# Expert stage of a graph-plus-mixture layer: the combination fused in by an accumulating scatter, the first matrix transposed

## Chip, cores and metric

The kernel runs on one core of a Trainium2 chip (trn2). The metric is device time in microseconds (us), the median of several executions; lower is better. All data are float32 unless said otherwise.

## What is computed

A layer over 6250 nodes of width 512. A graph attention over 100000 edges and a linear attention over all nodes give `x`; then a mixture of experts follows, two of eight experts per node, which is the part that the change touches:

```python
x = x + gnn(xn, edges) + mix(xn)                  # graph stages, left as they are
xf = layernorm(x)
logits = xf @ router_w                            # [6250, 8]
gate_vals, idx = top_k(logits, 2); gates = softmax(gate_vals)
for e in range(8):
    h = relu(xf @ w1[e] + b1[e]) @ w2[e] + b2[e]  # w1 512x256, w2 256x512
    y = layernorm(xf + h) * gamma[e] + beta[e]
    out += sum(where(idx == e, gates, 0)) * y
return x + out
```

## The kernel before, in words

The kernel is one program of consecutive blocks. Each block holds one instruction stream for each engine (TensorE `pe`, VectorE `dve`, ScalarE `act`, GpSimd `pool`, and SyncE `sp`, which only issues DMAs); the streams meet at the end of each block, and inside it only semaphores order them. Each stream is executed strictly in its written order, and a wait holds everything behind it on that engine. Nodes are worked in 49 tiles of 128 rows (`NT`), padded to 6272 (`NP`).

The stages that matter here are these.

- **Graph stages** (up to about 3167 us). The last one writes, per node tile, `x2` (the residual stream) to `x2_rows` (L895) and its layer norm `xf` to `xf_rows` (L899), both in DRAM.
- **Routing block** (L1233 to L1353, about 3167 to 3271 us). VectorE finds the two best experts of each node and the gates (`gates`, L1302), counts nodes per expert, and gives every (node, pick) pair a slot in a list that is sorted by expert and padded, per expert, to whole tiles of 128 slots: `ST` = 105 tiles at most. `token_of` (128 x 128 int32, one column per slot tile) names the node of each slot and is ready last (L1353); `expert_of` names the expert of each slot tile; `slot_of` names the two slots of each node. Meanwhile GpSimd's queue loads all expert weights into SBUF (L1247): `w1` and `w2` of 4 MB each, and `b2`, `gamma`, `beta` of 2 MB each, repeated over the partitions.
- **Expert block** (L1356 to L1510, about 3271 to 3901 us), one pass per slot tile, 105 in all. GpSimd copies the tile's column of `token_of` to `idx2` (L1391) and gathers the 128 rows of `xf_rows` (`xs`, L1393, an indirect DMA). TensorE turns the tile by four transposes (L1451, `turn`), ScalarE copies it out (`xsT`, L1423), TensorE forms the hidden layer (L1459, moving operand `w1`, 256 columns, eight instructions since float32 takes two each) and adds `b1` by a one-row matmul (L1461), ScalarE applies ReLU (L1428), TensorE turns the hidden tile (L1471), ScalarE copies it (L1436), TensorE multiplies by `w2` (L1479). Beside that GpSimd adds `b2` to the gathered rows (`z0`, L1400, shown as `z<-xs,b`), VectorE adds that to the product (`z`, L1504), takes mean and variance (L1506, L1508), GpSimd forms the inverse deviation (`zsd`, L1412 and L1414, shown as `zsd<-`), and VectorE normalizes (L1494) and applies `gamma` (L1496) and `beta` (L1499). SyncE writes the result to `y_rows` (L1379).
- **Combination block** (L1512 to L1556, about 3901 us to the end), one pass per node tile, 49 in all. SyncE loads `x2` (L1525), GpSimd copies two slot columns (L1531) and gathers the node's two rows of `y_rows` (`ya`, `yb`, L1534), VectorE forms `x2 + gate0 * ya + gate1 * yb` (L1542, L1546), and ScalarE's queue writes `out` (L1554).

Loops are hand-pipelined. `lagged(eng, n, depth, ...)` yields, for step tau, the tiles tau, tau-1, tau-2 and so on (`now`, `back`, `back2` ...), so that one step of an engine's stream works on several tiles in turn. `hold` is a wait followed by an increment of a semaphore of the engine's own.

Of the kernel before, what the change touches and what calls it, by code (L numbers as in the profile page):

```python
# [63 lines left out]
def const_layout():  # L64
# [6 lines left out]
        "node_id": np.arange(NT)[None, :] * P + np.arange(P)[:, None],  # L71
# [70 lines left out]
def gps_layer(nc, a, out):  # L142
# [8 lines left out]
    x2_rows = dram("x2_rows", [NP, D])  # L151
    res_rows = dram("res_rows", [NP, D])
    xf_rows = dram("xf_rows", [NP, D])
    y_rows = dram("y_rows", [ST * P, D])

    with ExitStack() as whole:
# [677 lines left out]
        with ExitStack() as ag:  # L834
# [38 lines left out]
            with nc.Block() as block:  # L873
                @block.sync
                def _(sp):
# [9 lines left out]
                    for now, back, _, _, back4, back5 in lagged(sp, NT, 5):  # L885
# [6 lines left out]
                        if back4:  # L892
                            t, s, i = back4
                            sp.wait_ge(x2_ready, t + 3)
                            sp.dma_start(x2_rows[ds(t * P, P), :], x2[s][:]).then_inc(x2_out[s], 16)  # L895
                        if back5:
                            t, s, i = back5
                            sp.wait_ge(xf_ready, t + 3)
                            sp.dma_start(xf_rows[ds(t * P, P), :], xf[s][:]).then_inc(xf_out[s], 16)  # L899
# [309 lines left out]
        with ExitStack() as ex:  # L1209
            w1 = sb(ex, "w1", [P, NE, KC, F])  # L1210
            w2 = sb(ex, "w2", [P, NE, FC, D])
            b1 = sb(ex, "b1", [1, NE, F])
# [3 lines left out]
            gates = sb(ex, "gates", [P, 2, NT])  # L1216
            slot_of = sb(ex, "slot_of", [P, 2, NT], I32)
# [5 lines left out]
            with ExitStack() as ro:  # L1223
# [12 lines left out]
                zero16 = sb(ro, "zero16", [P, P], BF16)  # L1236
                ahead_ps, count_ps, token_ps = psum(ro, "ahead_ps"), psum(ro, "count_ps"), psum(ro, "token_ps")
                r_step, dif_ready, exp_ready, picks_ready, picks_counted, hot_ready, hot_used, zero_ready, tokens_done = (
                    sem("r_" + n) for n in ("step", "dif_ready", "exp_ready", "picks_ready", "picks_counted", "hot_ready", "hot_used",
                                            "zero_ready", "tokens_done"))  # L1240
                with nc.Block() as block:
                    @block.gpsimd
                    def _(pool):
                        nc.gpsimd.memset(zero16[:], 0.0).then_inc(zero_ready, 1)
                        for dst, src in ((w1[:], a["w1"]), (w2[:], a["w2"]), (b1[:], a["b1"]), (b2[:], a["b2"].partition_broadcast(P)),
                                         (gamma[:], a["gamma"].partition_broadcast(P)), (beta[:], a["beta"].partition_broadcast(P))):
                            nc.gpsimd.dma_start(dst, src).then_inc(weights_in, 16)  # L1247
# [23 lines left out]
                    def _(dve):  # L1271
# [30 lines left out]
                        step(V.tensor_tensor(gates[:, 1, :], dif[:, 1, :], gates[:, 0, :], ALU.mult))  # L1302

# [28 lines left out]
                        step(V.tensor_copy(slot_of[:], slot_f[:]))  # L1332

# [12 lines left out]
                        with dve.Fori(0, NT) as t:  # L1346
                            for k in (0, 1):
                                dve.wait_ge(hot_used, 2 * t + k + 1)
                                V.tensor_scalar(hot_hi[k][:], C["iota_row"], hi[:, k, ds(t, 1)], None, ALU.is_equal)
                                V.tensor_scalar(hot_lo[k][:], C["iota_row"], lo[:, k, ds(t, 1)], C["node_id"][:, ds(t, 1)],  # L1350
                                                ALU.is_equal, ALU.mult).then_inc(hot_ready, 1)
                        dve.wait_ge(tokens_done, 1)
                        step(V.tensor_copy(token_of[:], token_ps[:, 0:P]))  # L1353


            with ExitStack() as ep:  # L1356
                two = lambda name, shape, dt=F32: [sb(ep, f"{name}{s}", shape, dt) for s in (0, 1)]
                rows, rowsT, hid, hidT = two("xs", [P, D]), two("xsT", [P, D]), two("hid", [P, F]), two("hidT", [P, F])
                z0, z, zn, zg, y = two("z0", [P, D]), two("z", [P, D]), two("zn", [P, D]), two("zg", [P, D]), two("y", [P, D])
                idx2, zbn, zmv, zsd = two("idx2", [P, 1], I32), two("zbn", [P, 6]), two("zmv", [P, 2]), two("zsd", [P, 2])  # L1360
                T_ps, hT_ps = psum(ep, "xT_ps"), psum(ep, "hT_ps")
                hid_ps, o_ps = ([psum(ep, f"{n}{s}") for s in (0, 1)] for n in ("hid_ps", "o_ps"))
                rows_in, y_out = ([sem(f"{n}{s}") for s in (0, 1)] for n in ("xs_in", "y_out"))
                (idx_copied, T_done, T_ready, hid_done, hid_ready, hT_done, hT_ready, o_done, z0_ready, z_ready, zbn_ready, zmv_ready,
                 zvar_ready, zsd_ready, zn_ready, y_ready) = (sem("e_" + n) for n in (
                     "idx_copied", "T_done", "T_ready", "hid_done", "hid_ready", "hT_done", "hT_ready", "o_done", "z0_ready", "z_ready",
                     "zbn_ready", "zmv_ready", "zvar_ready", "zsd_ready", "zn_ready", "y_ready"))

                def expert(eng, t):
                    return eng.value_load(expert_of[:, ds(t, 1)], min_val=0, max_val=NE - 1)  # L1370

                with nc.Block() as block:
                    @block.sync
                    def _(sp):
                        for s in (0, 1):
                            sp.sem_inc(y_out[s], 16)
                        for t, s, i in tiles(sp, ST):
                            sp.wait_ge(y_ready, t + 1)
                            sp.dma_start(y_rows[ds(t * P, P), :], y[s][:]).then_inc(y_out[s], 16)  # L1379
                        sp.wait_ge(y_out[0], 16 * (ST // 2 + 2))  # L1380
                        sp.wait_ge(y_out[1], 16 * (ST // 2 + 1))

                    @block.gpsimd
                    def _(pool):
                        pool.wait_ge(weights_in, 16 * 6)

                        def gather(t, s):

                            hold(pool, T_done, t + 1)
                            hold(pool, z0_ready, t + 1)  # L1390
                            nc.gpsimd.tensor_copy(idx2[s][:], token_of[:, ds(t, 1)]).then_inc(idx_copied, 1)  # L1391
                            hold(pool, idx_copied, t + 1)
                            nc.gpsimd.indirect_dma_start(rows[s][:], None, xf_rows, bass.IndirectOffsetOnAxis(ap=idx2[s][:, 0:1], axis=0)).then_inc(rows_in[s], 16)  # L1393

                        def base(t, s, i):

                            e = expert(pool, t)
                            pool.wait_ge(rows_in[s], 16 * i + 16)
                            pool.wait_ge(z_ready, t + 1)
                            nc.gpsimd.tensor_tensor(z0[s][:], rows[s][:], b2[:, ds(e, 1), :].rearrange("p o d -> p (o d)"), ALU.add).then_inc(z0_ready, 1)  # L1400

                        pool.sem_inc(z0_ready, 2)
                        gather(0, 0)
                        gather(1, 1)
                        base(0, 0, 0)
                        gather(2, 0)
                        for t, s, i in tiles(pool, ST):
                            if not isinstance(t, int):
                                base(t + 1, 1 - s, i + s)
                                gather(t + 3, 1 - s)  # L1410
                            pool.wait_ge(zmv_ready, t + 1)
                            nc.gpsimd.tensor_tensor(zsd[s][:, 0:1], zmv[s][:, 1:2], C["ffn_eps"], ALU.add).then_inc(zvar_ready, 1)  # L1412
                            pool.wait_ge(zvar_ready, t + 1)
                            nc.gpsimd.tensor_tensor(zsd[s][:, 1:2], zsd[s][:, 0:1], C["minus_half"], ALU.pow).then_inc(zsd_ready, 1)  # L1414
                        pool.wait_ge(rows_in[0], 16 * (ST // 2 + 2))
                        pool.wait_ge(rows_in[1], 16 * (ST // 2 + 1))

                    @block.scalar
                    def _(act):
                        def turned(t, s):  # L1420
                            act.wait_ge(T_done, t + 3)
                            act.wait_ge(hid_done, t + 1)
                            nc.scalar.copy(rowsT[s][:], T_ps[:]).then_inc(T_ready, 1)  # L1423

                        def relu(t, s):
                            act.wait_ge(hid_done, t + 3)
                            act.wait_ge(hT_done, t + 1)
                            nc.scalar.activation(hid[s][:], hid_ps[s][:, 0:F], ACT.Relu).then_inc(hid_ready, 1)  # L1428

                        turned(0, 0)  # L1430
                        turned(1, 1)
                        relu(0, 0)
                        for t, s, i in tiles(act, ST):
                            act.wait_ge(hT_done, t + 3)
                            act.wait_ge(o_done, t + 1)
                            nc.scalar.copy(hidT[s][:], hT_ps[:, 0:F]).then_inc(hT_ready, 1)  # L1436
                            if not isinstance(t, int):
                                relu(t + 1, 1 - s)
                                turned(t + 2, s)

                    @block.tensor
                    def _(pe):
                        pe.wait_ge(weights_in, 16 * 6)
                        for one in (T_done, hid_done, hT_done, o_done):
                            pe.sem_inc(one, 2)
# [148 lines left out]
```

## Time and profile before

| | us |
|---|---|
| median of 3 runs | 4126.14 (4113.64 to 4151.09) |
| the profiled execution, its own time | 4131.03 |
| its span in the trace | 4128.9 |

The span is cut, by the first and last instructions of each block, into graph stages (0 to 3167), routing (3167 to 3271), experts (3271 to 3901) and combination (3901 to 4128.9). The profiled execution's own time is 2.1 us above its span, and 4.9 us above the median.

### The profile page before, as it was taken

To read this page: it belongs to the slowest core of one execution; us is meant where nothing else is said; L and a number is where in the kernel's file an instruction comes from. 1 tells how busy PE (TensorE), PEld (TensorE's weight loads), DVE (VectorE), ACT (ScalarE), POOL (GpSimd) and SP (SyncE) were. 2 spreads that over 40 slices of the span, in tenths; PEclk is the share of its full clock that TensorE was granted. 3 is DMA by queue.
4 is the path that set the end of the run, shared out by engine and by line. 5 is a ranking of instruction groups with operands and counts; after the bars stand their busy time and mean duration, and the time that the engine had idled before them with its cause. 6 is when DMAs were issued, how large, how long until landed. Compare 5 with 4: busy or idle time off the path is not lost. (4 is left out here: it accounts for less than half of the span.)

```text
span 4128.9 us, 72656 instructions
## 1 busy us (share of the span) xinstructions
PE 3078.6 (75%) x12688; PEld 1681.2 (41%) x12689; DVE 2343.0 (57%) x5390; ACT 1300.9 (32%) x3592; POOL 1821.6 (44%) x2090
## 2 busy tenths in 40 slices
PE   5899999999366767766777777767775899999600
PEld 5755566666222222222333333333333555555300
DVE  4477887776633444444445445454546577777633
ACT  2455211111034444343444434434342022222100
POOL 2255212222155555544445544434442166666554
PEclk9999999999688888888889988888887599999855
DMA  4255101111155555545455544444446022222377
GB/s 154 79 164 163 52 25 38 43 46 51 44 153 159 148 149 157 154 143 153 141 158 177 161 151 144 150 140 142 151 146 231 30 90 92 92 92 91 110 237 220
DMA packets 210473, 518.38 MB, mean 126 GB/s; under 512 B 32241, under 2 KB 44900, under 8 KB 209159
## 3 DMA queue, kind: packets, MB, share of 16 engines
q0 software_dynamic: 93472, 318.59, 25.9%
q1 hardware_dynamic: 109911, 186.56, 14.2%
q10 hardware_dynamic: 7056, 12.85, 0.8%
q8 instruction: 12, 0.20, 0.0%
q14 instruction: 22, 0.18, 0.0%
HBM read 425.86 MB, written 92.02 MB: 125 GB/s over the span
## 5 line engine op out<-in xcount | busy, mean ns | idle before, releaser
L1046 PE MATMUL acc_ps<-rows,W 128*128 128x512 f32 x1908 | 1097.2, 708 | 564.0 <-DVE W L1150 350.6
L929 POOL DMA_INDIRECT rows<-h_rows,idx x954 | 940.4, 986 | 1028.2 <-PE acc_ps L1046 668.9
L1046 PEld LDWEIGHTS acc_ps<-rows,W 128*128 128x128 f32 x1908 | 384.6, 222 | 1250.7 <-issue 1081.3
L1144 DVE TENSOR_TENSOR e_top<-e_pos,e_neg 128x384 f32<-128x384 f32 x318 | 169.6, 557 | 500.9 <-ACT e_neg L971 233.8
L970 ACT ACTIVATE e_pos<-pqb,es_col 128x128 f32<-128x128 f32 x954 | 373.1, 391 | 238.2 <-DVE e_top L1144 167.6
L971 ACT ACTIVATE e_neg<-pqb,es_col 128x128 f32<-128x128 f32 x954 | 368.6, 386 | 32.3 <-issue 32.1
L960 ACT COPY idx<-src_col 128x2 int32 x477 | 82.2, 188 | 855.3 <-SPq L911 436.5
L1150 DVE SCALAR_TENSOR_TENSOR W<-window,dst_col,e_top 128x128 f32<-128x128 f32 x954 | 280.2, 346 | 104.6 <-PE acc_ps L1046 89.3
L689 DVE TENSOR_SCALAR masked<-p_window,dst_col,hi_col 128x128 f32<-128x128 f32 x954 | 260.4, 343 | 43.3 <-DVE p_window L681 41.6
L1459 PE MATMUL hid_ps<-w,xsT 128*128 x840 | 212.3, 396 | 56.3 <-ACT xsT L1423 56.0
L667 POOL MEMSET top<- 128x768 f32 x48 | 35.4, 737 | 485.6 <-DVE folded L697 485.6
L1479 PE MATMUL o_ps<-w,hidT 128*128 x420 | 210.1, 623 | 0.8 <-ACT hidT L1436 0.8
L1459 PEld LDWEIGHTS hid_ps<-w,xsT 128*128 128x128 f32 x840 | 153.1, 192 | 97.8 <-issue 80.6
L481 POOL TENSOR_SCALAR hot<-lo_row,cst 128x1024 bf16<-128x1024 bf16 x51 | 144.9, 2841 | 107.9 <-PE row_ps L512 100.8
L777 PEld LDWEIGHTS q_ps<-pxnT,wqkv 128*128 128x128 f32 x1568 | 182.8, 192 | 23.4 <-issue 23.4
L768 PE MATMUL k_ps<-wqkv,pxnT 128*128 128x512 f32 x392 | 183.3, 611 | 0.0
L777 PE MATMUL q_ps<-pxnT,wqkv 128*128 128x128 f32 x1568 | 183.0, 275 | 0.0
L522 PE MATMUL h_ps<-wg,hxnT 128*128 128x512 f32 x392 | 182.8, 610 | 0.0
L1075 PE MATMUL a_y_ps<-fold_w,qd 128*128 128x512 f32 x392 | 176.7, 593 | 0.0
L772 PE MATMUL v_ps<-wqkv,pxnT 128*128 128x512 f32 x392 | 176.2, 592 | 0.0
L1400 POOL TENSOR_TENSOR z<-xs,b 128x512 f32<-128x512 f32 x105 | 155.2, 1478 | 36.5 <-issue 33.8
L1154 DVE TENSOR_TENSOR w_sum<-w_sum,W 128x768 f32<-128x768 f32 x159 | 152.6, 960 | 20.1 <-issue 0.8
(256 smaller groups left out, 4686.5 us busy)
## 6 DMA issues: line engine op xcount, KB each, us to landing
y_rows<-y SPq DMA_DIRECT2D x105, 256.0 KB, 2.0
lo_row<-src_lo SPq DMA_DIRECT2D x102, 256.0 KB, 3.2
rows<-h_rows,idx POOLq DMA_INDIRECT x954
xb<-in_x SPq DMA_DIRECT2D x49, 256.0 KB, 2.6
h_rows<-hb SPq DMA_DIRECT2D x49, 256.0 KB, 2.0
fold_w<-in_x SPq DMA_DIRECT2D x49, 256.0 KB, 2.6
res_rows<-fold_w SPq DMA_DIRECT2D x49, 256.0 KB, 2.0
a_own<-h_rows SPq DMA_DIRECT2D x49, 256.0 KB
```

Source lines behind the costliest of these rows:

```text
L522: last = nc.tensor.matmul(h_ps[s][:], hT[s][:, c, :], wg[:, c, :], start=(c == 0), stop=(c == KC - 1))
L689: put = nc.vector.tensor_scalar(masked[:, j, :], window[:], dst_col[:, ds(at_tile + j, 1)], hi_col[:, ds(at_tile + j, 1)], ALU.is_equal, A ...
L768: last = nc.tensor.matmul(k_ps[:], xnT[s][:, c, :], wqkv[:, c, D:2 * D], start=(c == 0), stop=(c == KC - 1))
L777: last = nc.tensor.matmul(q_ps[:, j * P:(j + 1) * P], wqkv[:, c, j * P:(j + 1) * P], xnT[s][:, c, :], start=(c == 0), stop=(c == KC - 1))
L929: nc.gpsimd.indirect_dma_start(G[j][:], None, h_rows, bass.IndirectOffsetOnAxis(ap=idx[:, j:j + 1], axis=0)).then_inc(row_in[j], 16)
L970: nc.scalar.activation(e_pos[:, half, j, :], pqb[s][:, 0, :], ACT.Exp, bias=es_col[:, ds(at_tile + (half * HT + j), 1)])
L971: last = nc.scalar.activation(e_neg[:, half, j, :], pqb[s][:, 1, :], ACT.Exp, bias=es2_col[:, ds(at_tile + (half * HT + j), 1)])
L1046: nc.tensor.matmul(acc_ps[s][:], W[:, j, :], G[j][:], start=False, stop=False, skip_group_check=True).then_inc(row_used, 1)
L1075: last = nc.tensor.matmul(y_ps[:], qd[s][:, c, :], fold_w[:, c, :], start=(c == 0), stop=(c == KC - 1))
L1150: nc.vector.scalar_tensor_tensor(W[:, j, :], window[:], dst_col[:, ds(at_tile + j, 1)], e_top[:, half, j % HT, :], ALU.is_equal, ALU.min). ...
L1459: nc.tensor.matmul(hid_ps[s][:, 0:F], rowsT[s][:, c * P:(c + 1) * P], w1[:, ds(e, 1), c, :].rearrange("p o f -> p (o f)"), start=(c == 0), ...
L1479: last = nc.tensor.matmul(o_ps[s][:], hidT[s][:, f * P:(f + 1) * P], w2[:, ds(e, 1), f, :].rearrange("p o d -> p (o d)"), start=(f == 0), ...
```

## The change

The combination block is gone. In its place each slot tile is weighted by its gate and added to its rows of `out` by an indirect DMA with addition (a scatter that accumulates); the graph stage now writes `x2` straight to `out`. Both picks of a node are in different slot tiles, and each scatter waits until the one before it has landed.

- **Constants and tables.** `node_id` becomes `node_no` (one higher), so that empty slots, which hold 0, can be told; they are pointed at 128 rows past the end (`nobody`), one per partition. `xf_rows` gets these 128 rows and 8 more columns, the weight of the node under each expert; `out` gets 128 rows too.
- **Routing.** Three VectorE operations form `weight` (128 x 49 x 8); SyncE writes it in one DMA into the last 8 columns of `xf_rows`, 6272 pieces of 32 bytes, and zeros into the extra rows; `slot_of` is gone; two more small steps end the stage. `w1` is no longer loaded here (5 loads in place of 6).
- **Expert block.** The gathered rows have 520 columns, in a ring of 4. The index columns are copied by SyncE's DMAs (`idx_get` for the gather, `idx_add` for the scatter, rings of 4) and no longer by GpSimd. `w1` of the tile's expert (512 KB) is loaded for every slot tile, into a ring of 2. The first product is formed transposed (stationary `w1`, moving `rowsT`, 128 columns, 16 instructions), so that the hidden tile needs no turning and no second copy, and `b1` is the bias of ScalarE's ReLU. ScalarE does the normalization (`zn`) with scale and bias that VectorE prepares (`zrn`, with the gate multiplied in). GpSimd still adds `b2` to the gathered rows (`xb`) and forms `zsd`, and issues the scatter.

The streams of SyncE and GpSimd in the expert block, and the order of the others:

```python
# SyncE
for now, _, back2, _, _ in lagged(sp, ST, 4, 1, R4):
    if now:
        t, b, i = now
        if not isinstance(t, int) or t >= R4:
            sp.wait_ge(rows_in[b], 16 * i)
        sp.dma_start(idx_get[b][:], token_of[:, ds(t, 1)]).then_inc(get_in[b], 16)
        (e,) = experts(sp, t, 1)
        sp.wait_ge(hid_done, t + 1)
        sp.dma_start(w1[b % 2][:], a["w1"][:, ds(e, 1), :, :].rearrange("p o c f -> p (o c) f")).then_inc(w1_in[b % 2], 16)
    if back2:
        t, b, i = back2
        s, i2 = halves(b, i)
        if not isinstance(t, int) or t >= R4:
            sp.wait_ge(y_out[s], 16 * i2 - 16)
        sp.dma_start(idx_add[b][:], token_of[:, ds(t, 1)]).then_inc(add_in[b], 16)
# GpSimd
for now, _, back2, _, back4, _, back6 in lagged(pool, ST, 6, 1, R4):
    if now:
        t, b, i = now
        hold(pool, get_in[b], 16 * i + 16)
        hold(pool, z0_ready, t + 1)
        nc.gpsimd.indirect_dma_start(rows[b][:], None, xf_rows, bass.IndirectOffsetOnAxis(ap=idx_get[b][:, 0:1], axis=0)).then_inc(rows_in[b], 16)
    if back2:
        t, b, i = back2
        s = b % 2
        (e,) = experts(pool, t, 1)
        hold(pool, rows_in[b], 16 * i + 16)
        hold(pool, z0_ready, t - 1 + R4)
        nc.gpsimd.tensor_tensor(xb[s][:], rows[b][:, 0:D], b2[:, ds(e, 1), :].rearrange("p o d -> p (o d)"), ALU.add).then_inc(xb_ready, 1)
    if back4:
        t, b, i = back4
        s = b % 2
        pool.wait_ge(zmv_ready, t + 1)
        pool.wait_ge(zrn_ready, t + 1)
        nc.gpsimd.tensor_tensor(zsd[s][:, 0:1], zmv[s][:, 1:2], C["ffn_eps"], ALU.add).then_inc(zvar_ready, 1)
        pool.wait_ge(zvar_ready, t + 1)
        nc.gpsimd.tensor_tensor(zsd[s][:, 1:2], zsd[s][:, 0:1], C["minus_half"], ALU.pow).then_inc(zsd_ready, 1)
    if back6:
        t, b, i = back6
        s, i2 = halves(b, i)
        if not isinstance(t, int) or t > 0:
            hold(pool, y_out[1 - s], 16 * i2 + 16 * s)
        hold(pool, add_in[b], 16 * i + 16)
        hold(pool, y_ready, t + 3)
        nc.gpsimd.indirect_dma_start(out, bass.IndirectOffsetOnAxis(ap=idx_add[b][:, 0:1], axis=0), y[s][:], None,
                                     compute_op=ALU.add).then_inc(y_out[s], 16)
# halves(s, i) returns s % 2, 2 * i + s // 2: for tile t, its parity and t // 2
# TensorE, step tau:  turn(tau); hidden(tau-1) after w1_in; product with w2 (tau-2)
# ScalarE, step tau:  copy xsT(tau); two ReLUs with bias (tau-1); zn(tau-3) = z * zrn0 + zrn1
# VectorE, step tau:  zrn(tau-3), two operations of 128x1, after zsd(tau-3);
#                     gate(tau-2), two of 128x1; z(tau-2) = o_ps + xb;
#                     zn * gamma (tau-4); y(tau-4) = beta * gate + that, after y_out of tile tau-6;
#                     mean and variance (tau-2)
```

The routing's new operations:

```diff
+sp.wait_ge(weight_ready, 1)
+sp.dma_start(xf_rows[0:NP, D:D + NE].rearrange("(t p) e -> p t e", p=P), weight[:]).then_inc(kept, 16)
+sp.wait_ge(kept, 48)
...
+V.tensor_tensor(spare[:], pick[:, 0], every_expert(gates[:, 0, :]), ALU.mult)
+step(V.tensor_tensor(weight[:], pick[:, 1], every_expert(gates[:, 1, :]), ALU.mult))
+V.tensor_tensor(weight[:], weight[:], spare[:], ALU.add).then_inc(weight_ready, 1)
...
-step(V.tensor_copy(slot_of[:], slot_f[:]))
...
-step(V.tensor_copy(token_of[:], token_ps[:, 0:P]))
+step(V.tensor_scalar(unlisted[:], token_ps[:, 0:P], 0.0, C["nobody"], ALU.is_equal, ALU.mult))
+step(V.scalar_tensor_tensor(token_f[:], token_ps[:, 0:P], -1.0, unlisted[:], ALU.add, ALU.add))
+step(V.tensor_copy(token_of[:], token_f[:]))
```

## Rows read from the trace of the kernel before

**Rows 1.** Busy time by engine, share of the span and instructions (page).

```profile
PE 3078.6 (75%) x12688; PEld 1681.2 (41%) x12689; DVE 2343.0 (57%) x5390; ACT 1300.9 (32%) x3592; POOL 1821.6 (44%) x2090
```

**Rows 2.** Windows by stage: routing, experts, combination; columns in the first line.

```profile
core 0: us, PE busy (x) PEld busy (x) DVE busy (x) ACT busy (x) POOL busy (x), PEclk, DMA share, GB/s
...
3167.00:3271.00 104.00, 70.17 (x202) 50.27 (x202) 75.35 (x259) 0.41 (x2) 3.52 (x7) 0.50 0.34 141
3271.00:3901.00 630.00, 552.82 (x2104) 332.59 (x2104) 458.62 (x631) 131.16 (x316) 393.13 (x529) 0.97 0.27 88
3901.00:4128.90 227.90, 0.00 (x0) 0.00 (x0) 72.26 (x98) 0.00 (x0) 112.94 (x147) 0.50 0.74 226
```

**Rows 3.** Timeline of one slot tile: start us, us, instruction, idle before it and releaser.

```profile
3506.52 0.60 PE L1451 MATMUL xT_ps<-cst,xs 128*128 128x128 f32 x4
...
3507.89 1.99 PE L1459 MATMUL hid_ps<-w,xsT 128*128 x8 [0.54 <-ACT xsT L1423]
...
3508.69 0.18 POOL L1412 TENSOR_TENSOR zsd<-zmv,cst 128x1 f32<-128x1 f32 x1 [0.85 <-DVE zmv L1508]
3508.94 0.58 POOL L1414 TENSOR_TENSOR zsd<-zsd,cst 128x1 f32<-128x1 f32 x1
...
3510.12 1.71 POOL L1400 TENSOR_TENSOR z<-xs,b 128x512 f32<-128x512 f32 x1 [0.60 <-issue]
3510.43 1.98 PE L1479 MATMUL o_ps<-w,hidT 128*128 x4
...
3512.25 0.60 PE L1451 MATMUL xT_ps<-cst,xs 128*128 128x128 f32 x4
...
3513.24 1.03 POOL L1393 DMA_INDIRECT xs<-xf_rows,idx  x1 [0.82 <-POOL idx L1391]
```

**Rows 4.** Groups of instructions, experts stage: busy us, mean ns, idle before and releaser.

```profile
L1400 POOL TENSOR_TENSOR z<-xs,b 128x512 f32<-128x512 f32 x105 | 155.2, 1478 | 36.5 <-issue 33.8 <-DMA xs<-xf_rows,idx 0.6
...
L1496 DVE TENSOR_TENSOR zg<-zn,gamma 128x512 f32<-128x512 f32 x105 | 126.3, 1203 | 15.6
```

**Rows 5.** Groups of instructions, combination stage.

```profile
L1542 DVE SCALAR_TENSOR_TENSOR part<-ya,gates,cx 128x512 f32<-128x512 f32 x49 | 36.7, 749 | 141.1 <-DMA ya<-y_rows,idx 141.0
```

**Rows 6.** Two SyncE DMAs in sequence, the second waits for the first.

```profile
43.96 0.26 SPq L242 DMA_DIRECT2D ranges_d<-lin_i  x1
45.46 0.21 SPq L244 DMA_DIRECT2D ranges<-ranges_d  x1
```

**Rows 7.** DMA issues: KB each, median us from issue to landing (page's part 6 at length).

```profile
xb<-in_x SPq DMA_DIRECT2D x49, 256.0 KB, 2.6
...
xs<-xf_rows,idx POOLq DMA_INDIRECT x107, 3.5
...
ya<-y_rows,idx POOLq DMA_INDIRECT x49, 3.9
...
router<-in_router SPq DMA_DIRECT2D x1, 16.0 KB, 1.7
```

**Rows 8.** SyncE issues back to back, end of the graph stage.

```profile
3142.91 0.43 SPq L891 DMA_DIRECT2D a_xr<-res_rows  x1
3143.38 0.42 SPq L895 DMA_DIRECT2D x_rows<-a_x  x1
```

**Rows 9.** A gather right behind another one, end of the graph stage.

```profile
3118.68 0.94 POOL L929 DMA_INDIRECT rows<-h_rows,idx  x1 [0.31 <-issue]
```

**Rows 10.** First slot tiles of the experts stage, TensorE at the lower clock.

```profile
3276.94 1.26 POOL L1400 TENSOR_TENSOR z<-xs,b 128x512 f32<-128x512 f32 x1 [0.61 <-DMA xs<-xf_rows,idx]
...
3279.68 3.70 PE L1459 MATMUL hid_ps<-w,xsT 128*128 x8
...
3290.81 3.78 PE L1479 MATMUL o_ps<-w,hidT 128*128 x4
```

**Rows 11.** Routing stage: the second gate is formed.

```profile
3177.27 0.21 DVE L1302 TENSOR_TENSOR gates<-dif,gates 128x49 f32<-128x49 f32 x1
```

**Rows 12.** SyncE's DMA queue over the span: packets, MB, share of 16 engines.

```profile
q1 hardware_dynamic: 109911, 186.56, 14.2%
```

More of the change, by code:

```diff
@@ L1360, in gps_layer @@
[L1360 to L1367, printed above, removed]
@@ L1369, in expert @@
-                def expert(eng, t):
-                    return eng.value_load(expert_of[:, ds(t, 1)], min_val=0, max_val=NE - 1)
+                ring = lambda n, name, shape, dt=F32: [sb(ep, f"{name}{s}", shape, dt) for s in range(n)]
+                R4 = 4
+                rows, gate = ring(R4, "xs", [P, D + NE]), ring(R4, "gate", [P, 2])
+                idx_get, idx_add = ring(R4, "idx_get", [P, 1], I32), ring(R4, "idx_add", [P, 1], I32)
+                w1, rowsT, hidT = ring(2, "w1", [P, KC, F]), ring(2, "xsT", [P, KC, P]), ring(2, "hidT", [P, FC, P])
@@ new lines, in gps_layer @@
+                xb = ring(2, "xsb", [P, D])
+                xb_ready = sem("e_xb_ready")
+                z, zn, y = ring(2, "z", [P, D]), ring(2, "zn", [P, D]), ring(2, "y", [P, D])
+                zbn, zmv, zsd, zrn = ring(2, "zbn", [P, 6]), ring(2, "zmv", [P, 2]), ring(2, "zsd", [P, 2]), ring(2, "zrn", [P, 2])
+                T_ps, hid_ps, o_ps = ([psum(ep, f"{n}{s}") for s in (0, 1)] for n in ("xT_ps", "hid_ps", "o_ps"))
+                rows_in, get_in, add_in = ([sem(f"{n}{s}") for s in range(R4)] for n in ("xs_in", "get_in", "add_in"))
@@ L1372, in gps_layer, with experts, halves @@
+                def experts(eng, t, n):
+                    _, found = nc.values_load_multi_w_load_instructions(expert_of[:, ds(t, n)], [eng.engine], min_val=0, max_val=NE - 1)
+                    return found
+                def halves(s, i):
+                    return s % 2, 2 * i + s // 2
                 with nc.Block() as block:
@@ L1383, in _ @@
                     @block.gpsimd
                     def _(pool):
[L1385 to L1414, printed above, removed]
@@ L1430, in _ @@
[L1430 to L1439, printed above, removed]
@@ new lines, in _ @@
+                        act.wait_ge(weights_in, 16 * 5)
+                        act.sem_inc(T_ready, 2)
+                        act.sem_inc(hid_ready, 2)
+                        act.sem_inc(zn_ready, 2)
+                        for now, back, _, back3 in lagged(act, ST, 3, 1, R4):
+                            if now:
+                                t, b, i = now
+                                s = b % 2
+                                act.wait_ge(T_done, t + 3)
+                                act.wait_ge(hid_done, t + 1)
+                                nc.scalar.copy(rowsT[s][:].rearrange("p c k -> p (c k)"), T_ps[s][:]).then_inc(T_ready, 1)
+                            if back:
+                                t, b, i = back
+                                s = b % 2
+                                (e,) = experts(act, t, 1)
+                                hold(act, hid_done, t + 3)
+                                hold(act, o_done, t + 1)
+                                for f in range(FC):
+                                    last = nc.scalar.activation(hidT[s][:, f, :], hid_ps[s][:, f * P:(f + 1) * P], ACT.Relu,
+                                                                bias=b1[:, ds(e, 1), f:f + 1].rearrange("p o f -> p (o f)"))
+                                last.then_inc(hid_ready, 1)
+                            if back3:
+                                t, b, i = back3
+                                s = b % 2
+                                act.wait_ge(zrn_ready, t + 3)
+                                act.wait_ge(y_ready, t + 1)
+                                nc.scalar.activation(zn[s][:], z[s][:], ACT.Identity, bias=zrn[s][:, 1:2], scale=zrn[s][:, 0:1]).then_inc(zn_ready, 1)
```

261 lines of the change are left out of this document (126 added, 135 removed).

## The prediction

> **What bounds the kernel now.** I read the page's busy times first, then the windows by stage, then the timeline inside the stage that changes, then the groups of instructions and the DMA issues. The busy times [rows 1] say that TensorE works 75% of the span; that is an average over stages with different limits. The windows [rows 2] separate them: routing takes 104 us, experts 630 us at a clock of 0.97, the combination 227.9 us with TensorE idle and DMA at 0.74. The two stages that the change rewrites take 630 + 227.9 = 857.9 us.
>
> In the experts stage one slot tile takes 3512.25 - 3506.52 = 5.73 us, from one turn to the next [rows 3]. TensorE's queue is what repeats without a gap worth the name: turn, wait of 0.54 for ScalarE's copy, hidden 1.99, bias, product 1.98. GpSimd is close behind: `zsd` 0.18 + 0.58, `z<-xs,b` 1.71 (1.478 on the mean [rows 4]), index copy, gather 1.03 after a gap of 0.82 [rows 3]. In the combination VectorE waits 141 us for gathered rows [rows 5]: that stage is latency of gathers, which land in 3.9 us [rows 7].
>
> **The change, step by step.** What one would hope for: the 227.9 us go, and TensorE gets shorter (no bias matmul, no second turning, no wait for the copy). Whether the rest keeps 5.73 us per tile depends on what each queue holds, so I followed each wait.
>
> *The loop that closes.* SyncE at step tau issues `idx_get(tau)`, then `w1(tau)`, and then, ahead of `idx_add(tau-2)`, waits for `y_out`. With t = tau-2 that wait asks for t//2 - 1 scatters of t's parity, so the last one asked for is that of tile t-4 = tau-6. Only when it has landed can SyncE go to step tau+1 and issue `idx_get(tau+1)`. GpSimd at step tau gathers tile tau (which needs `idx_get(tau)`), adds `b2` for tau-2, forms `zsd` for tau-4, and last scatters tile tau-6. So: `idx_get(tau)` lands, gather, add, `zsd`, scatter(tau-6), it lands, `idx_add`, `idx_get(tau+1)`. All in series, once per tile. The ring of 4 for `idx_add` is filled two steps behind while it is emptied six steps behind, and the wait of the filling stands in the same queue as the next gather's index. Behind it in SyncE's queue wait every later `idx_get` and `w1`; behind GpSimd's wait for the index stand the addition, `zsd` and the scatter.
>
> Its terms, each with the value taken and its ends:
> - Scatter, from issue to landing. The trace has no accumulating scatter. Below stands the gather of the same 256 KB, 3.5 [rows 7], if the addition costs nothing; above, that gather and a second pass over DRAM like the busier gathers, 3.5 + 3.9 = 7.4 [rows 7]. It reads each row of DRAM before it writes; I add the 1.7 of a small transfer [rows 7] to 3.5 and take 5.2, nearest to the gather.
> - SyncE wakes and issues `idx_add`: 0.1 (0 to 0.1), then one step of its issues, 3143.38 - 3142.91 = 0.47 [rows 8], to `idx_get`.
> - `idx_get`, 128 pieces of 4 bytes. Below 45.46 - 43.96 = 1.50 from one small DMA's issue to that of the next, which waits for it [rows 6]; above 2.6 for 256 KB; the router's 16 KB take 1.7 [rows 7], and I take that.
> - GpSimd's gap ahead of the gather: 0.31 right behind another [rows 9], 0.82 behind a wait [rows 3]; since it has been waiting already, 0.3. The gather 1.03 (0.94 to 1.03) [rows 3, 9].
> - Gap 0.60 and the addition of `b2`. The trace has 1.26 where VectorE is idle [rows 10] and 1.71 beside it [rows 3]; in this loop VectorE has had its long wait before, so 1.26.
> - `zsd`: gap 0.25 (0 to 0.25), then from 3508.69 to the end of the power at 3509.52, 0.83 [rows 3].
> - Gap ahead of the scatter: 0.31 to 0.82 [rows 3, 9]; 0.55.
>
> Sum: 5.2 + 0.1 + 0.47 + 1.7 + 0.3 + 1.03 + 0.60 + 1.26 + 0.25 + 0.83 + 0.55 = 12.3 us per tile. With all lower ends (gaps 0.31) it is 9.4, with all upper ends (gaps 0.82, addition 1.71) 16.9. I carry 9.5 and 17.
>
> *What this hides.* TensorE: even at the lower of its two levels, as the first tiles show it, hidden takes 3.70 and product 3.78 [rows 10], with a turn of twice 0.60 [rows 3] and no bias 8.7 us, below 12.3; so the clock, which is granted at 0.97 now [rows 2] and should fall to near 0.5 with TensorE idle most of each period, costs nothing, and the transposed form gains nothing. If the loop were not there, it would save of each 5.73 the copy's wait of 0.54 [rows 3] and the bias and turning beside it. VectorE: `z` + `b2`, gamma (1.203 on the mean [rows 4]), y (0.749, a scalar-tensor-tensor of 512 columns [rows 5]), statistics, and four operations of one column at some 0.2 (as the gates' 0.21 [rows 11]) stay near 5 us. ScalarE has fewer. `w1` is asked for two products ahead and has over a period to land. So no engine comes due ahead of the loop unless its period falls to 8.7 us.
>
> *Fill and drain.* Steps 0 to 5 have no scatter to wait for; each waits for TensorE's slow start and an index load, about 6 us, so 36. After the last gather come six steps with scatters alone, each behind the landing of the one before: 5.2 + 0.55, so 34. Between them 105 - 6 = 99 steps at 12.3: 1218.
>
> *Routing.* Three operations of 392 columns at under 0.75 (the 512-column one [rows 5]) and two more of 128 columns, less the slot copy: +3 us. The 6272 pieces of 32 bytes: SyncE's queue moved 109911 packets in 14.2% of 16 engines' 4128.9 us [rows 12], 0.142 * 4128.9 * 16 / 109911 = 0.085 us each, so 6272 * 0.085 / 16 = 33 us after the gates at 3177.3 [rows 11]; the routing goes on to 3271 [rows 2], 94 us of cover, and I count nothing. At three times this price it would just show. The missing `w1` load saves nothing either: the loads had landed long before 3271, which the low DMA share of 0.34 there [rows 2] allows.
>
> *Sum.* 3271 + 3 + 1 (entering the block) + 36 + 1218 + 34 = 4563 for the span, against 4128.9; with the 2.1 around the span 4565, less the 4.9 by which the profiled execution lay above the median: 4560 us, 10.5% slower.
>
> A rule of the Trainium skill would make it less. The page "DMA: Bandwidth & Descriptors", section "Anatomy of one DMA — SWDGE (gpsimd) path", fits a GpSimd DMA as about 2.0 us plus bytes over 436e3 per us. For 256 KB that is 2.6 us, an estimate that leaves the addition out; with it for the scatter the period would be 9.7 and the time some 4300. The trace speaks for more, since the same page's 2.6 stands beside a gather that landed in 3.5 [rows 7].
>
> **The rivals.**
> - *GpSimd's own work is the bound (not slower).* The one mechanism is that SyncE's wait for the scatter is satisfied before it gets there, so that only GpSimd's instructions are in series: gap 0.31 + gather 1.03, gap 0.60 + addition 1.478, 0.25 + 0.83, gap 0.82 + scatter 1.03 = 6.35 us [rows 3, 4, 9]. Then 3275 + 36 + 99 * 6.35 + 34 + 2.1 - 4.9 = 3971 us, 3.8% faster. For it: GpSimd is nearly full already, at 393 of 630 us without its gaps [rows 2]. Against it: the order in SyncE's stream, which leaves no way round. It decides from where the period falls under 7.95 us, since (4126 - 3275 - 70 + 2.8) / 99 = 7.9. The Trainium skill bears on this rival: "GPSIMD Engine Reference", section "Specifications", says that GpSimd's access to SBUF is shared with VectorE where the latter reads two SBUF inputs. The trace agrees with it at 1.26 against 1.71 for one addition [rows 10, 3]; two full-width VectorE operations of that sort would still stand beside GpSimd's.
> - *The accumulating scatter is dear (slower still).* If it adds row by row, read, then write, and lands in 10 to 15 us, the period is 17.1 to 22.1 and the time 5035 to 5530. For it: nothing in the trace bounds its price from a row of its own. Against it: gathers of 128 rows from the same DRAM land in 3.5.
> - *The edges of the loop differ.* GpSimd gets its index sooner than I think, and TensorE at the lower level bounds: turn, hidden and product 8.7 us, so a period of about 9 [rows 3, 10]: 3275 + 70 + 99 * 9 - 2.8 = 4233, 2.6% slower.
>
> **How the numbers follow.** Forecast (series loop, 9.5 to 17 per tile) 0.82; GpSimd bound 0.08; dear scatter 0.06; about 9 us 0.02; the last 0.02 for a period near 7.9 and no change. The range runs over the forecast's own bounds: 3275 + 70 + 99 * 9.5 - 2.8 = 4283 and with 17 5025; so 4280 to 5030, which leaves out under 2 in 10. A measurement of this kernel can tell about 1% from no change. Faster by over 1%: 0.08. Within 1%: 0.02. Slower by over 1%: 0.90.
>
> **What would show it.** In the changed kernel the experts stage should run from about 3275 to the end at an even 12 us per tile, with DMA's share low and TensorE's clock near 0.5. GpSimd's longest wait should stand before the gather and end with the landing of `idx_get`; SyncE's longest wait should end with a scatter's landing. From a scatter's issue to its landing I expect 5.2, from `idx_get`'s 1.7. The chain that ended last should alternate between scatter, SyncE and GpSimd, with no TensorE in it. I am wrong if tiles follow each other at 6 to 7 us, or if the chain runs through TensorE or VectorE, or if GpSimd waits before its scatter for `y` and not before its gather.

## The result, and the profile after

The changed kernel takes 4543.89 us (median of 10 runs, 4507.09 to 4567.67) against 4123.77 us for the kernel before (median of 10, 4106.85 to 4161.22): ratio 1.1002, 95% interval 1.0954 to 1.1049. It is 10% slower. The prediction said 4560 us, in a range of 4280 to 5030.

The windows of the changed kernel by part: routing, the steps up to the first scatter, the steps with gather and scatter, the last scatters (columns as in [rows 2]).

```profile
3177.00:3281.00 104.00, 67.53 (x202) 49.98 (x202) 76.56 (x264) 0.24 (x1) 3.39 (x7) 0.50 0.31 108
3281.00:3324.00 43.00, 25.19 (x118) 20.26 (x119) 7.22 (x24) 8.04 (x18) 15.38 (x18) 0.70 0.41 117
3324.00:4500.00 1176.00, 616.47 (x2355) 473.45 (x2354) 316.94 (x881) 198.41 (x392) 454.05 (x490) 0.75 0.42 88
4500.00:4548.00 48.00, 11.51 (x48) 8.29 (x48) 17.60 (x42) 5.90 (x10) 16.90 (x18) 0.61 0.31 39
```

Experts and combination took 630 + 227.9 us [rows 2]; now the experts alone take 1267 us, of which 1176 go to 98 steps of 12.0 us on the mean. In these no compute engine is full: TensorE is busy for 616 of 1176 us, GpSimd for 454, VectorE for 317. Before, one tile took 5.73 us [rows 3].

The timeline of one step of the changed kernel, from SyncE's issue of one `idx_add` to the next (start us, us, instruction, idle before it and releaser). It answers to [rows 3]:

```profile
3700.28 0.50 SPq L1414 DMA_DIRECT2D idx_add<-token_of  x1
3700.91 0.51 SPq L1405 DMA_DIRECT2D idx_get<-token_of  x1
...
3703.59 1.01 POOL L1425 DMA_INDIRECT xs<-xf_rows,idx_get  x1 [6.70 <-DMA idx_get<-token_of]
3704.62 1.27 POOL L1432 TENSOR_TENSOR xsb<-xs,b 128x512 f32<-128x512 f32 x1
3705.84 0.21 POOL L1438 TENSOR_TENSOR zsd<-zmv,cst 128x1 f32<-128x1 f32 x1
3706.12 0.57 POOL L1440 TENSOR_TENSOR zsd<-zsd,cst 128x1 f32<-128x1 f32 x1
3706.73 0.16 DVE L1539 TENSOR_TENSOR zrn<-zsd,gate 128x1 f32<-128x1 f32 x1 [7.78 <-POOL zsd L1440]
...
3707.20 1.62 POOL L1448 DMA_INDIRECT out<-y,idx_add  x1 [0.50 <-issue]
...
3707.51 1.12 PE L1466 MATMUL xT_ps<-cst,xs 128*128 128x128 f32 x4 [5.89 <-DMA xs<-xf_rows,idx_get]
...
3708.42 3.62 PE L1476 MATMUL hid_ps<-xsT,w 128*128 128x128 f32 x16
...
3712.20 0.50 SPq L1414 DMA_DIRECT2D idx_add<-token_of  x1
```

GpSimd sits idle for 6.70 us ahead of this gather and then works through to the scatter, with one gap of 0.5 us ahead of it; VectorE waits 7.78 us for GpSimd. The chain that ended last shows what fills GpSimd's idle time (start us, us, what; the same step):

```profile
3695.28 4.88 DMA out<-y,idx_add
...
3700.28 0.50 SPq L1414
...
3700.91 1.69 DMA idx_get<-token_of
...
3704.62 1.27 POOL xsb L1432
...
3707.20 4.99 DMA out<-y,idx_add
```

SyncE's waits between 3400 and 4400 us say the same in one line: 84 waits in 84 steps, all for a scatter's landing, 790.2 of the 1000 us in total.

```profile
SPq L1414 <- DMA out<-y,idx_add: 790.2, 84, 10.6
```

The DMA issues of the same stretch (the last number is the median time in us from issue to landing):

```profile
idx_get<-token_of SPq DMA_DIRECT2D x84, 0.5 KB, 1.7
xs<-xf_rows,idx_get POOLq DMA_INDIRECT x83, 3.8
out<-y,idx_add POOLq DMA_INDIRECT x83, 4.9
```

### The profile page after: what moved, and what is told of

Read it like the earlier page. It is cut to its first block and busy times, and to the rows that moved or that the text cites. A ratio compares the mean times of both kernels' runs of the same rounds, so it can differ in the third digit from the quotient of the medians.

```text
span 4548.0 us, 74330 instructions
## 1 busy us (share of the span) xinstructions
PE 3175.7 (70%) x13104; PEld 1845.5 (41%) x13105; DVE 2155.9 (47%) x5611; ACT 1384.3 (30%) x3696; POOL 1802.7 (40%) x1939
## 5 line engine op out<-in xcount | busy, mean ns | idle before, releaser
L1466 PE MATMUL xT_ps<-cst,xs 128*128 128x128 f32 x420 | 115.4, 429 | 578.9 <-DMA xs<-xf_rows,idx_get 578.9
L1425 POOL DMA_INDIRECT xs<-xf_rows,idx_get x105 | 105.8, 1008 | 787.0 <-DMA idx_get<-token_of 565.4
L1539 DVE TENSOR_TENSOR zrn<-zsd,gate 128x1 f32<-128x1 f32 x105 | 16.7, 159 | 798.3 <-POOL zsd L1440 796.2
L1476 PE MATMUL hid_ps<-xsT,w 128*128 128x128 f32 x1680 | 355.0, 400 | 0.0
L1476 PEld LDWEIGHTS hid_ps<-xsT,w 128*128 128x128 f32 x1680 | 350.1, 316 | 0.5 <-issue 0.5
L1466 PEld LDWEIGHTS xT_ps<-cst,xs 128*128 128x128 f32 x420 | 74.6, 215 | 663.4 <-DMA xs<-xf_rows,idx_get 496.4
L1518 ACT ACTIVATE zn<-z,zrn 128x512 f32<-128x512 f32 x105 | 85.5, 815 | 639.4 <-DVE zrn L1540 638.2
L1486 PE MATMUL o_ps<-w,hidT 128*128 x420 | 224.3, 661 | 0.0
L1448 POOL DMA_INDIRECT out<-y,idx_add x105 | 170.6, 1625 | 64.9 <-issue 54.3
```

What stands on the lines that cost most here:

```text
L1448: nc.gpsimd.indirect_dma_start(out, bass.IndirectOffsetOnAxis(ap=idx_add[b][:, 0:1], axis=0), y[s][:], None, compute_op=ALU.add).then_inc( ...
L1466: last = nc.tensor.transpose(T_ps[s][:, c * P:(c + 1) * P], rows[b][:, c * P:(c + 1) * P], C["ident"])
L1476: last = nc.tensor.matmul(hid_ps[s][:, f * P:(f + 1) * P], w1[s][:, c, f * P:(f + 1) * P], rowsT[s][:, c, :], start=(c == 0), stop=(c == K ...
L1486: last = nc.tensor.matmul(o_ps[s][:], hidT[s][:, f, :], w2[:, ds(e, 1), f, :].rearrange("p o d -> p (o d)"), start=(f == 0), stop=(f == FC ...
```

## Experiments

The period below is always the time from the first to the last scatter's issue over 104; that of the changed kernel is (4536.1 - 3324.1) / 104 = 11.65 us, since the last six steps, without a gather, take only about 6 us each and the 98 before them 12.0. Each group of runs shares its runs of the kernel before, whose median was 4074.0, 4112.8 and 4056.7 us in the three groups (4123.8 beside the changed kernel); so ratios and periods are compared across groups, and times only within one. Runs without an interval are one execution.

**1. Fill `idx_add` later, and nothing else.** SyncE's wait then asks for the scatter of tile tau-8.

```diff
-for now, _, back2, _, _ in lagged(sp, ST, 4, 1, R4):
+for now, _, _, _, back2, _, _, _, _ in lagged(sp, ST, 8, 1, R4):
```

> SyncE fills idx_add four steps behind the gather's index and no longer two, so its wait asks for the scatter of tile tau-8, which landed long before. Nothing else is changed. Series theory (one tile takes 12.0 us because the next gather's index is queued behind the wait for the scatter of tile tau-6): landing 4.9, index issue 0.5 and index landing 1.7 leave the series; GpSimd's own instructions are left, near the 6.1 us that the last steps of the stage show already, where no index is waited for. Period 6 to 7.5 us, time 3950 to 4100 us, faster than both kernels. Rival (the chain of scatters in GpSimd's own stream, each behind the landing of the last, is what takes 12 us): the wait on y_out stands in GpSimd's stream as before, time stays at 4540. Rival (the DMA queues are crowded by w1's 512 KB per tile): the period stays over 10 us.

Measured: 4011.87 us, ratio to before 0.9862 (0.9820 to 0.9904); period (4010.9 - 3262.1) / 104 = 7.20 us. One changed loop header turned a kernel that is 10% slower than before into one that is 1.4% faster. The chain of scatters in GpSimd's stream, which is unchanged here, is not what took 12 us. The wait for a scatter is gone from SyncE, and another stands in its place (SyncE's waits, 3400 to 3950 us):

```profile
SPq L1408 <- PE hid_ps L1476: 341.0, 76, 8.7
```

SyncE waits there for the hidden product of tile tau-2 (`hid_done`) ahead of the load of `w1`, and the next index stands behind that load. The chain of this run goes round through it, with no scatter in it (start us, us, what):

```profile
3657.01 4.32 DMA xs<-xf_rows,idx_get
...
3662.49 2.81 PE hid_ps L1476 x16
...
3665.47 0.35 SPq L1408
...
3666.08 0.52 SPq L1414
...
3666.72 3.88 DMA idx_get<-token_of
...
3671.59 3.97 DMA xs<-xf_rows,idx_get
```

**2. A plain scatter** (the addition to `out` is left out).

```diff
-indirect_dma_start(out, IndirectOffsetOnAxis(...), y[s][:], None, compute_op=ALU.add)
+indirect_dma_start(out, IndirectOffsetOnAxis(...), y[s][:], None)
```

> The scatter writes its rows in place of adding them (left out: the addition to out). Series theory: the period falls by just what the scatter's landing falls; if a plain scatter lands in 3.8 us like the gather in place of 4.9, to 10.9 us and the time to some 4430. If the addition costs nothing, period and time stay (12.0, 4540). A fall of the period larger than that of the landing would speak against the series.

Measured: 4258.34 us; period (4245.0 - 3244.1) / 104 = 9.62. From issue to landing, and how long the instruction holds GpSimd (ns: least, median, most):

```profile
out<-y,idx_add POOLq DMA_INDIRECT x56, 2.8
...
L1448 POOL DMA_INDIRECT out<-y,idx_add x105: 957/1058/1483, 3244.1 to 4245.0; - x105
```

4.9 became 2.8, 2.1 less, and the period fell by 11.65 - 9.62 = 2.03. Without the six last steps, which are outside the loop, it fell by 2.1: from 12.0 to (4214.1 - 3244.1) / 98 = 9.9. I had put the plain scatter at the gather's 3.8; it is quicker than that. That the period follows the landing one to one is what a series asks for.

**3. A quarter of `w1`** (from the third tile on, three quarters of each first matrix are left out).

```diff
+if isinstance(t, int) and t < 2:
     sp.dma_start(w1[b % 2][:], a["w1"][:, ds(e, 1), :, :]...)
+else:
+    sp.dma_start(w1[b % 2][:, 0, :], a["w1"][:, ds(e, 1), 0, :]...)
```

> After the first two tiles only a quarter of w1 (128 KB in place of 512 KB) is loaded per tile (left out: three quarters of each expert's first matrix). Series theory: the load is issued behind the index, lands in 3.6 us, and is done before the scatter is issued, some 4.9 us after the index; only the gather runs beside it, and no step waits for the gather's landing. Period within 0.3 us of 12.0, time 4510 to 4545. Crowding theory: scatter and index land sooner by more than 1 us in all, time under 4440.

Measured: 4490.17 us; period (4476.4 - 3262.9) / 104 = 11.67, against 11.65; scatter 4.9 and index 1.7, both as in the changed kernel. The time is below the 4510 that I had written down, but its stage begins earlier (first scatter at 3262.9 and not 3324.1); the stage itself did not move. In the changed kernel three quarters of the 512 KB per tile cost nothing.

**4. `b2` added by TensorE.**

```diff
 # TensorE, after the two products with w2
+nc.tensor.matmul(o_ps[s][:], C["ones_row"][0:1, :], b2[0:1, ds(e, 1), :]..., start=False, stop=True)
 # GpSimd
-nc.gpsimd.tensor_tensor(xb[s][:], rows[b][:, 0:D], b2[:, ds(e, 1), :]..., ALU.add)
 # VectorE
-nc.vector.tensor_tensor(z[s][:], o_ps[s][:], xb[s][:], ALU.add)
+nc.vector.tensor_tensor(z[s][:], o_ps[s][:], rows[b][:, 0:D], ALU.add)
```

> b2 is added by a one-row matmul into the product's PSUM tile, VectorE adds the gathered rows to that, and GpSimd's addition (1.27 us) is gone; SyncE is as in the changed kernel. Series theory: the addition stands between gather and scatter, so the period falls by 1.2 to 1.3 us to 10.7, time 4410 to 4430, though TensorE gets 2 instructions more. Theory that landings and not instructions bound the tile: nothing changes, 4540.

Measured: 4394.31 us; period (4380.6 - 3285.1) / 104 = 10.53, so 1.12 less, near the 1.27 of the addition; over the 98 steps with a gather it is (4343.7 - 3285.1) / 98 = 10.8 against 12.0, 1.2 less. GpSimd's stream of one step (timeline):

```profile
3705.13 1.01 POOL L1424 DMA_INDIRECT xs<-xf_rows,idx_get  x1 [6.48 <-DMA idx_get<-token_of]
3706.16 0.20 POOL L1430 TENSOR_TENSOR zsd<-zmv,cst 128x1 f32<-128x1 f32 x1
3706.44 0.57 POOL L1432 TENSOR_TENSOR zsd<-zsd,cst 128x1 f32<-128x1 f32 x1
3707.49 1.61 POOL L1440 DMA_INDIRECT out<-y,idx_add  x1 [0.48 <-issue]
```

The idle time ahead of the gather is what it was, 6.48 against 6.70; only the work between gather and scatter shrank. An engine that is idle over half the time (454 of 1176 us busy in the changed kernel) still adds to the period with each instruction that stands in the loop.

**5. Both: later `idx_add`, `b2` on TensorE.** This asks what holds 7.20 us in experiment 1.

> idx_add filled four steps behind, and b2 added by TensorE as in b2_on_tensor. With idx_add_late alone a tile takes 7.2 us, and its chain runs hidden, w1's wait on SyncE, index load (3.9 us there, behind the 512 KB of w1), gather (3.5 to 5), turn, hidden. Second-series theory: SyncE's wait for hid_done of tile tau-2, ahead of the next index, closes a second loop that spans two tiles and has no GpSimd addition in it; taking the addition away leaves 6.9 to 7.2 us per tile and 3980 to 4015 us. GpSimd theory (its own instructions are the bound at 7.2, as my rival before the result had it near 6.35): the period falls by 1.27 to some 5.9 us, time 3880.

Measured: 4093.68 us, ratio 0.9950 (0.9910 to 0.9991); period (4096.3 - 3324.6) / 104 = 7.42. GpSimd's addition is gone and nothing was gained, so GpSimd is not the bound there; the loop through `hid_done` stands, and the chain of this run holds the same pieces as that of experiment 1. Period and time lie above the 7.2 and 4015 that I had written, the time in a group whose kernel before was 39 us slower as well; against experiment 1 this run is even a little slower (0.9950 against 0.9862), and why was not tried. The index load is dearer than in the changed kernel, and it is issued right behind 512 KB of `w1` in the same queue (DMA issues, 3400 to 3950 us):

```profile
w<-in_w SPq DMA_DIRECT2D x73, 512.0 KB, 3.8
...
idx_get<-token_of SPq DMA_DIRECT2D x74, 0.5 KB, 4.5
```

The same 0.5 KB take 1.7 us in the changed kernel, where `w1` is issued after it. The DMA engines are also busier here (0.65 against 0.42), and no run separates the two.

**6 and 7. `w1` asked for two steps behind the index as well;** 7 has `b2` on TensorE too.

```diff
+for now, _, w1_for, _, back2, _, _, _, _ in lagged(sp, ST, 8, 1, R4):
     if now: ...   # idx_get(tau) alone
+    if w1_for: ... # wait for hid_done of tile tau-4, load w1 of tile tau-2
     if back2: ... # idx_add(tau-4)
```

> SyncE asks for w1 two steps behind the gather's index and for idx_add four behind; b2 stays on GpSimd. (SyncE's three waits are also followed by an increment of a semaphore of its own.) Second-series theory: the wait for hid_done now holds up an index only four tiles later, so that loop costs a quarter of 14 us per tile and is out of the way; left is GpSimd's own work, 6.0 to 6.4 us, time 3900 to 3940. GpSimd or DMA theory of the 7.2 us: time stays at 4010.

> All three: w1 two steps behind, idx_add four behind, b2 added by TensorE. No loop through SyncE and no addition on GpSimd: the next bound is the chain of scatters, 4.9 us of landing and about 0.5 between landing and the next issue, or VectorE and TensorE near 5. Period 5.4 to 5.8 us, time 3830 to 3890, faster than the kernel before by 4 to 6%. If each accumulating scatter lands later once gathers and w1 run beside it (they end before it in the changed kernel), 6 us and 3900.

Measured: 6 took 4052.28 us, ratio 0.9834 (0.9785 to 0.9883), period (3995.3 - 3266.1) / 104 = 7.01; 7 took 4032.34 us, ratio 0.9813 (0.9784 to 0.9843), period (4033.6 - 3296.1) / 104 = 7.09. Both forecasts failed, by 0.6 us and more per tile; that of 7 named the cause, a scatter that lands later beside other loads, and put it too low, at 6 us. The loop through `hid_done` is gone, and that is worth 0.2 us at most (7.20 to 7.01), since the next bound was already there. From 3700 to 3760 us the chain of 7 (start us, us, what) holds scatters and GpSimd's notice of them, and no other work; over 3400 to 3950 us the scatters' landings are 72% of it:

```profile
3705.07 6.15 DMA out<-y,idx_add
...
3712.34 6.21 DMA out<-y,idx_add
...
3726.73 6.97 DMA out<-y,idx_add
3733.74 0.08 issue
3733.84 0.08 issue
3733.93 0.57 issue
```

Here the chain of accumulating scatters does decide, as no run before had shown: each waits for the last to land, and lands in 6.2 us at the median (the row is that of 6), where it took 4.9 in the changed kernel.

```profile
out<-y,idx_add POOLq DMA_INDIRECT x77, 6.2
```

**8. Experiment 7 with a quarter of `w1`** (the edit of 3 in the kernel of 7).

> late_w1_behind_b2 with only a quarter of w1 loaded per tile after the first two (left out: three quarters of each first matrix). There the chain is scatter after scatter, each landing in 6.2 to 6.9 us with about 1.0 between landing and next issue, where the changed kernel's lands in 4.9 alone. Crowding theory: the scatter is late because w1 and the gather run beside it (DMA share 0.62); with 128 KB in place of 512 KB it lands in 5.0 to 5.4, period 6.0 to 6.4, time some 90 us under late_w1_behind_b2. Theory that scatters issued this densely are slow by themselves (or that the gather of the same rows' table slows them): landing and time stay.

Measured: 3925.45 us; period (3911.7 - 3252.2) / 104 = 6.34, against 7.09; the scatter:

```profile
out<-y,idx_add POOLq DMA_INDIRECT x70, 5.4
```

The same three quarters of `w1` that were worth nothing in experiment 3 are worth 0.75 us per tile here. The difference is what runs beside the scatter: in the changed kernel `w1` has landed when it is issued, and the gather lands at about that moment (3703.59 + 3.8 against 3707.20).

**9 and 10. `w1` resident in SBUF,** `idx_add` four behind; 10 with `b2` on TensorE. The stationary operand stays in the ring of two, into which ScalarE now copies the expert's matrix.

```diff
+w1 = sb(ex, "w1", [P, NE, KC, F])         # loaded in the routing block, as before the change
 # ScalarE, step tau, ahead of the copy of xsT
+hold(act, hid_done, t + 1)
+nc.scalar.copy(w1c[s][:]..., w1[:, ds(e, 1), :, :]...).then_inc(w1c_ready, 1)
 # SyncE: no w1, no wait for hid_done
```

> w1 stays in SBUF, loaded during routing as in the kernel before, and ScalarE copies the expert's 1024 columns to the ring of two (about 1.1 us, ScalarE has over 4 us to spare); idx_add is filled four steps behind; b2 stays on GpSimd. SyncE has only indices to load and waits for no hidden product. Crowding theory: the scatter lands near 5.0, the chain of scatters asks for 6.0 us per tile, GpSimd's own work (gather 1.0, addition 1.27 to 1.7, zsd 0.8, scatter 1.62, gaps of about 1.5) for 6.3 to 6.7: period 6.3 to 6.7, time 0.955 to 0.965 of before. If crowding isn't the cause, 7.1 us and 0.98.

> As w1_resident, and b2 added by TensorE. GpSimd has 5.0 us of work then; the chain of scatters is the bound at 5.0 + 1.0 = 6.0 us per tile, time 0.945 to 0.955 of before. If ScalarE's copy of w1 comes late for the hidden product, 6.5 us and more, and TensorE would wait for it.

Measured: 9 took 3886.04 us, ratio 0.9565 (0.9525 to 0.9606), period (3889.6 - 3261.3) / 104 = 6.04; 10 took 3880.11 us, ratio 0.9558 (0.9527 to 0.9588), period (3866.6 - 3241.1) / 104 = 6.01. Both beat the kernel before by 4.4% and the changed kernel by 13% (0.9565 / 1.1002 = 0.869). In 9 the scatter is back at 4.9 us:

```profile
out<-y,idx_add POOLq DMA_INDIRECT x75, 4.9
```

and GpSimd has little idle time left, busy for 356.7 of the 450 us from 3400 on (timeline of one step of 9):

```profile
3702.67 1.62 POOL L1446 DMA_INDIRECT out<-y,idx_add  x1 [0.73 <-issue]
3704.59 1.29 POOL L1423 DMA_INDIRECT xs<-xf_rows,idx_get  x1 [0.31 <-issue]
3705.90 1.29 POOL L1430 TENSOR_TENSOR xsb<-xs,b 128x512 f32<-128x512 f32 x1
3707.16 0.18 POOL L1436 TENSOR_TENSOR zsd<-zmv,cst 128x1 f32<-128x1 f32 x1
3707.42 0.57 POOL L1438 TENSOR_TENSOR zsd<-zsd,cst 128x1 f32<-128x1 f32 x1
3708.67 1.62 POOL L1446 DMA_INDIRECT out<-y,idx_add  x1 [0.68 <-issue]
```

The two gaps that are not its own, 0.31 and 0.68, are small, and the chain of 9 from 3700 to 3730 us runs almost wholly over GpSimd's instructions and gaps. So by its trace 9 is bound by GpSimd, as my first rival had it, at 6.04 where it said 6.35 (and I had written 6.3 to 6.7 ahead of the run). That GpSimd alone holds it is not shown: the landing of 4.9 and about 1.0 from landing to next issue make near 6 us as well, and experiment 10, which takes 1.27 us from GpSimd, shortens the period by 0.03 only. In the stretch from 3700 to 3730 us the chain of 10 runs through gather, TensorE and VectorE. Which of these holds 10 was not tried.

## Why the prediction was right

The mechanism held: the loop, its order and its members are those that the traces and experiment 1 show. That the time came out within 16 us is in part luck, since errors in size cancelled almost wholly: scatter, addition and `zsd` were put too high, the gap ahead of the gather too low. The terms of the sum, for one step as in the timeline above:

| term | predicted us | measured us |
|---|---|---|
| scatter, issue to landing | 5.2 | 4.88 to 4.99 |
| landing to issue of `idx_get` | 0.57 | 0.75 |
| `idx_get` to landing | 1.7 | 1.69 |
| gap ahead of the gather | 0.3 | 0.99 |
| gather's instruction | 1.03 | 1.01 |
| gap and addition of `b2` | 0.60 + 1.26 | 0.02 + 1.27 |
| gap and `zsd` | 0.25 + 0.83 | 0 + 0.80 |
| gap ahead of the scatter | 0.55 | 0.51 |
| period | 12.3 | 11.92 to 12.0 |

The gap of 0.99 is 3703.59 - 3700.91 - 1.69; the period is 3712.20 - 3700.28 = 11.92 for this step and (4500.42 - 3324.08) / 98 = 12.0 over all.

- **The loop through SyncE** was the bound. Experiment 1 takes it away alone and the period falls by 4.45 us; experiments 2 and 4 shorten it by a known piece each (2.1 and 1.27) and the period of the 98 steps follows by 2.1 and 1.2; experiment 3 changes something outside it and nothing moves.
- **The scatter's price** had ends of 3.5 and 7.4 and the value nearest to the gather, 5.2, was 0.3 too high. The way to it was not right in its parts: the instruction itself takes 1.62 us and not the gather's 1.01, and a plain scatter lands 1 us sooner than a gather, so the addition costs 2.1 us on top of 2.8 and not 1.7 on top of 3.5.
- **Gaps.** I put 0.3 ahead of the gather because GpSimd had been waiting already; a GpSimd that has waited long takes 0.99 from the index's landing to the gather's start. In return the gap of 0.60 ahead of the addition is gone (its register load runs under the gather). I read both from [rows 3, 9] and gave them to the wrong instruction.
- **TensorE's clock** fell, but not to the 0.5 that I wrote: it is granted 0.75 over the stage, against 0.97 [rows 2]. In the step above TensorE has been idle for 5.89 us, and turn and hidden product then run at a granted 0.50 (3707.5 to 3712.0 us), the lower level, the latter in 3.62 us; the product of the next step, which ends at 3725.5, takes 1.88 us and is granted 1.00 from 3724.0 on, the upper level. It cost nothing, as no step of the chain shown holds a TensorE instruction. For the same reason the transposed form should have gained nothing; no run tries it alone.
- **Routing.** I counted 3 us for the new steps and they cost 0.2: from the first VectorE instruction to the last it takes 3281.05 - 3177.18 = 103.9 us, and 103.7 before. The three operations on `weight` fill time in which VectorE waited for TensorE's counts (an idle time of 2.31 us before, 0.55 now). The 6272 pieces landed in 22.2 us where my bound was 33, well inside the 94 us of cover.
- **Fill and drain.** From the first index load to the first scatter it takes 42.5 us. My 36, with the 6.5 from an index load's issue to the scatter's in my first full step (12.3 - 5.2 - 0.57, rounded), make the same. From the last scatter that has a gather beside it to the end it takes 4548.0 - 4500.4 = 47.6 us, where I had 5.8 + 34 = 39.8. The six scatters after it and the last landing fit, at 4536.1 + 4.9 - 4500.4 = 40.6; the 7.0 us from there to the end of the program I had left out.
- **The sum, by stretches.** The stage began at 3281.5 and not 3275, 6.5 us later: the graph stages before it ended some 10 us later in this execution, and 3 us of routing were not spent. The end cost 8 more, and 98 steps at 12.0 in place of 12.3 took 29 off. That leaves 15 us under my 4563 for the span.
- **Rivals.** GpSimd as the bound at 6.35 does not appear when the loop is cut, as I had priced it: first comes a second loop through SyncE, the wait for `hid_done` ahead of the next index, at 7.2. The prediction says when `w1` is asked for and did not follow what stands behind that wait. (The period under which this rival decides is 7.92 us by its own sum, not 7.95.) The dear scatter is a matter of company: 4.9 us in the changed kernel, 6.2 to 7.0 beside `w1` and a gather. It never came near the 10 to 15 of the rival, but it is the bound in experiments 6 and 7. The third rival, about 9 us with TensorE as the bound, does not appear: the chain shown of the changed kernel holds no TensorE.

The Trainium skill's fit for a GpSimd DMA ("DMA: Bandwidth & Descriptors", section "Anatomy of one DMA — SWDGE (gpsimd) path") gives 2.6 us for 256 KB, an estimate without the addition. The plain scatter of experiment 2 lands in 2.8 and bears it out for that direction; the gather's 3.8 and the accumulating scatter's 4.9 do not, and the measurements decide.

## What to carry to other kernels

Before counting an engine's work, write down for each in-order queue what is issued behind each wait. Here SyncE filled a ring of 4 for tile tau-2, so it waited until tile tau-6 had left the ring, and tile tau-6 was just the one that GpSimd scatters in the same step. Lag of the filling plus size of the ring was equal to the lag of the user. As the same queue also feeds the next step, that closes a loop: every landing, issue and gap in it is paid in full for every tile, with no engine full. Ask of each wait for which tile's event it waits and whether that event's issuer needs something from this queue. When one such loop is cut, look at once for the next wait in the same queue. Here there were two, and behind them a chain whose price depended on what runs beside it.

## What the runs showed of the hardware

- An accumulating scatter of 128 rows of 2 KB into DRAM holds GpSimd for 1.62 us and lands in 4.9; without the addition (experiment 2), 1.06 and 2.8. The gather of 128 rows of 520 columns takes 1.01 and 3.8 in the changed kernel.
- The same accumulating scatter lands in 6.2 us at the median beside 512 KB of loads and a gather, 5.4 beside 128 KB and a gather, and 4.9 beside the gather alone (experiments 6, 8 and 9).
- An index load of 0.5 KB lands in 1.7 us in the changed kernel, and in 4.5 in experiment 5, where it is issued in one queue behind 512 KB and the DMA engines are busier.
- From the landing that it waits for to GpSimd's next indirect DMA passes about 1 us (0.99 ahead of the gather in the step above, 0.98 ahead of the last scatter), most of it one stretch of 0.54 to 0.59 that the trace gives no cause for.
